# A gated attention and mixture block in float32: its attention sum taken from x ctx^T, with the stages reordered and unrolled

### What is the reference?

```python
def _L0_xattn_ref(inp_q, inp_k, inp_v, Wt, Wp, Wg, Wz, gn_w, gn_b):
    t = jnp.einsum('oc,bcd->bod', Wt, inp_v)
    p = jnp.einsum('oc,bcd->bod', Wp, inp_q)
    g = jnp.einsum('oc,bcd->bod', Wg, inp_k)
...
    att = jnp.sum(pg * gg, axis=-1, keepdims=True) * ATTN_SCALE
    x = (att * tg).reshape(b, c, d)
...
    y = jnp.einsum('goi,bgid->bgod', Wzg, xg).reshape(b, c, d)
...
    yn = ((yg - mu) * jax.lax.rsqrt(var + EPS)).reshape(b, c, d)
    return yn * gn_w[None, :, None] + gn_b[None, :, None] + residual

def _L0_ffn_ref(x, W_base, b_base, W_router, A_stack, B_stack):
    logits = xf @ W_router.T
    probs = jax.nn.softmax(logits, axis=-1)
    topk_p, topk_i = jax.lax.top_k(probs, TOP_K)
...
    h = jnp.einsum('nd,erd->ner', xf, A_stack)
    h = h * combine[..., None]
    lora_out = jnp.einsum('ner,eor->no', h, B_stack) * SCALING
    base_out = xf @ W_base.T + b_base
    out = base_out + lora_out

x = x + jnp.tanh(g_xattn[0]) * _L0_xattn_ref(_layernorm(x, axis=-1), ctx_4096, ctx_4096, ...)
x = x + jnp.tanh(g_ffn[0]) * _L0_ffn_ref(_layernorm(x, axis=-1), ...)
```

### Which lines change?

The sum over columns of (Wp xn)(Wg ctx) is taken in another order: S = x ctx^T (256 by 256) by two halves of the depth from copies of x and ctx that lie depth-major in device memory (`s_part`), then Wp S (`q_products`), then a row-wise product with Wg (`att_sum`). The scale of the layernorm is applied to S; its mean is taken out through one more column of S and a projection of the column sums of ctx (`gammas`). The depth-major copies are loaded beside x and ctx, and split into high and low parts in place of xn. The stages have a new order on every engine and all steps are unrolled. The residual is built in the buffer that x was loaded into (three of them, in turn), VectorE adds the scaled FFN to it from PSUM (`epilogue`), and the output is stored from there. The FFN weights come in twelve pieces over three buffers, not six over two.

```diff
+            def load_t(b, j):
+                if b == 1 and j < 2:
+                    sp.wait_ge(t_lo_first if by_vector(0, j) else t_lo, 1)
+                elif b >= 1:
+                    sp.wait_ge(t_lo, t_lo_count(b, j - 2) if j >= 2 else t_lo_count(b - 1, j + 2))
+                src = (ctx_t, x_t)[j % 2][b][:, j // 2 * KH:(j // 2 + 1) * KH, :]
+                sp.dma_start(t_place(b, j), src).then_inc(t_landed(b, j)[0], 16)
...
+                elif b >= 3:
+                    sp.wait_ge(stored[b % 3][t], 16 * (b // 3))
+                sp.dma_start(xb[b % 3][:, t, :], x_v[b][:, t, :]).then_inc(x_landed(b, t)[0], 16)
...
             def store(b, t):
-                sp.wait_ge(added, credited(T, b, t + 1))
-                sp.dma_start(out_v[b][:, t, :], fin).then_inc(stored, 16)
...
+            def t_low(b, j):
+                pool.wait_ge(t_hi, 4 * b + j + 1)
+                hi, lo = t_parts(b, j)
+                nc.gpsimd.tensor_tensor(lo, t_place(b, j), hi.bitcast(F32), ALU.subtract).then_inc(t_lo, 1)
...
-            def add(b, t):
-                pool.wait_ge(resid_ready, count(T, b, t + 1))
-                pool.wait_ge(banks_read, banks_read_by(b, t))
-                nc.gpsimd.tensor_tensor(fin, fin, resid[:, t, :], ALU.add).then_inc(added, 1)
+            def residual(b, t):
+                pool.wait_ge(x1s_ready, 2 * b + t + 1)
+                at = xb[b % 3][:, t, :]
+                nc.gpsimd.tensor_tensor(at, at, tf_bias[:, :], ALU.add).then_inc(resid_ready, 1)
...
+            for i in range(1, NB):
+                residual(i - 1, 0)
+                residual(i - 1, 1)
+                if i + 1 < NB:
+                    t_low(i + 1, 0)
+                    t_low(i + 1, 1)
                 rstd_group(i)
-                add(i - 1, 0)
+                if i + 1 < NB:
+                    c_low(i + 1, 0)
+                    c_low(i + 1, 1)
+                    t_low(i + 1, 2)
+                    t_low(i + 1, 3)
                 rstd_x1(i)
-                add(i - 1, 1)
...
+            def t_high(b, j):
+                landed, count = t_landed(b, j)
+                act.wait_ge(landed, count)
+                if b == 1 and j < 2:
+                    act.wait_ge(s_half, 1)
+                elif b >= 1 and j < 2:
+                    act.wait_ge(s_done, b)
+                elif b >= 1:
+                    act.wait_ge(s_half, b + 1)
+                nc.scalar.activation(t_parts(b, j)[0], t_place(b, j), ACT.Copy).then_inc(t_hi, 1)
+
+            def c_high(b, t):
+                act.wait_ge(c_loaded[t], 16 * (b + 1))
+                if b >= 1:
+                    act.wait_ge(y_done, 4 * b)
+                nc.scalar.activation(cs[0][:, t, :], c_raw[:, t, :], ACT.Copy, accum_out=csum[:, t:t + 1])\
+                    .then_inc(c_hi, 1)
+
+            def s_high(b):
+                act.wait_ge(s_done, b + 1)
+                act.wait_ge(x_rstd_ready, b + 1)
+                for m in range(T):
+                    nc.scalar.activation(s_in[0][:, m, :], s_bank[m][:, 0:CE], ACT.Copy, scale=x_rstd[:, m:m + 1])\
+                        .then_inc(s_hi_ready, 1)
...
+            def x1_shift(b, t):
+                act.wait_ge(gn_scale_ready, b + 1)
+                at = xb[b % 3][:, t, :]
+                nc.scalar.activation(at, at, ACT.Identity, bias=gn_shift[:, t:t + 1]).then_inc(x1s_ready, 1)
...
-            def finish(b, t):
-                act.wait_ge(fin_scalars_ready, count(1, b, 1))
-                act.wait_ge(stored, credited(16 * T, b, 16 * t))
-                act.wait_ge(ffn_done, count(T, b, t + 1))
...
+            def att_sum(b):
+                dve.wait_ge(gam_ready, b + 1)
+                for m in range(T):
+                    dve.wait_ge(q_done, 2 * b + m + 1)
+                    nc.vector.tensor_tensor_reduce(att_prod[:, m, :], q_bank[m][:, 0:CE], wg_e[:, m, :], 1.0, 0.0,
+                                                   ALU.mult, ALU.add, row_sums[:, m, 0:1]).then_inc(att_done, 1)
...
+            def epilogue(b, t, n):
+                if n == 0:
+                    dve.wait_ge(resid_ready, 2 * b + t + 1)
+                    dve.wait_ge(fin_ready, b + 1)
+                dve.wait_ge(ffn_done, 6 * b + 3 * t + n + 1)
+                at = xb[b % 3][:, t, part_cols(n)]
+                src = first_bank[t][:, BASE:WIDTH[0]] if n == 0 else rest_bank[n - 1][:, 0:WIDTH[n]]
+                nc.vector.scalar_tensor_tensor(at, src, fin_scale[:, t:t + 1], at, ALU.mult, ALU.add)\
+                    .then_inc(epi_done, 1)
...
+            def s_part(b, h):
+                x_parts, c_parts = (first_x, first_c) if b == 0 and h == 1 else (t_x, t_c)
+                for j in (2 * h, 2 * h + 1):
+                    if by_vector(b, j):
+                        pe.wait_ge(t_lo_first, t_lo_count(b, j))
+                    else:
+                        pe.wait_ge(t_lo, t_lo_count(b, j))
+                if h == 0 and b >= 1:
+                    pe.wait_ge(y_copied, 4 * b)
+                for m in range(T):
+                    last = steps_of(s_bank[m][:, 0:CE], x_parts,
+                                    lambda w, k: w[:, k - h * KH, m * P:(m + 1) * P],
+                                    c_parts, lambda v, k: v[:, k - h * KH, :],
+                                    range(h * KH, (h + 1) * KH), KD)
+                last.then_inc(s_done if h else s_half, 1)
+
+            def gammas(b):
+                pe.wait_ge(c_hi, 2 * b + 2)
+                if b == 0:
+                    pe.wait_ge(wg_t_loaded, 16)
+                if b >= 2:
+                    pe.wait_ge(epi_done, 6 * (b - 2) + 4)
+                for m in range(T):
+                    for k in range(T):
+                        last = nc.tensor.matmul(gam_bank[:, m:m + 1], wg_t[:, k, m * P:(m + 1) * P],
+                                                csum[:, k:k + 1], start=(k == 0), stop=(k == T - 1))
+                last.then_inc(gam_done, 1)
+
+            def q_products(b):
+                if b == 0:
+                    pe.wait_ge(wp_ready, 1)
+                pe.wait_ge(s_lo_ready, 2 * b + 2)
+                for m in range(T):
+                    if b >= 1:
+                        pe.wait_ge(xt_lo_ready, NQ * (b - 1) + 3 + m)
+                    steps_of(q_bank[m][:, 0:CE], w_p, lambda w, k: w[:, k, m * P:(m + 1) * P],
+                             s_in, lambda v, k: v[:, k, :], range(T), T).then_inc(q_done, 1)
...
-            def p_chunk(b, n):
-
-                chunk(w_p, xs, p_bank[n % 2][:, :], n).then_inc(p_done, 1)
-
-            def g_chunk(b, n):
-
-                chunk(w_g, cs, g_bank[n % 2][:, :], n).then_inc(g_done, 1)
-
-            def pair(b, n):
-                if n == 0:
-                    pe.wait_ge(x_lo_ready, count(T, b, T))
-                if n < 2:
-                    pe.wait_ge(banks_read, banks_read_by(b - 2, n))
...
+            def rest_chunk(b, t, n, ks=range(KD)):
+                if 0 in ks:
+                    w_ready(b, 4 * n + 3)
+                    if t == 1:
+                        pe.wait_ge(epi_done, 6 * b + n + 1)
+                    elif b + 1 < NB:
+                        pe.wait_ge(y_copied, 4 * (b + 1) + n)
+                    else:
+                        pe.wait_ge(epi_done, 6 * (b - 1) + 3 + n + 1)
+                ffn_steps(b, t, rest_bank[n - 1][:, 0:WIDTH[n]], n, ks)
...
-            def step(i, prepare):
-                transposes(i - 1, (0, 1))
-                pair(i, 2)
-                transposes(i - 1, (2, 3))
-                pair(i, 3)
-                y_products(i)
+            for i in range(1, NB + 1):
+                transposes(i - 1, 0)
+                transposes(i - 1, 1)
+                if 2 <= i < NB:
+                    s_part(i, 1)
+                transposes(i - 1, 2)
+                transposes(i - 1, 3)
+                if i < NB:
+                    gammas(i)
                 first_chunk(i - 1, 0)
-                sum_means(i, True)
+                if i < NB:
+                    q_products(i)
                 first_chunk(i - 1, 1)
...
+                y_product(i, 0)
+                hct_transpose(i - 1, 0)
+                y_product(i, 1)
+                y_product(i, 2)
+                hct_transpose(i - 1, 1)
+                y_product(i, 3)
+                rest_chunk(i - 1, 0, 1, range(0, 6))
+                sum_means(i)
+                rest_chunk(i - 1, 0, 1, range(6, 8))
+                loras(i - 1, 0, (0, 1))
+                rest_chunk(i - 1, 0, 2, range(0, 2))
                 sum_vars(i)
-                rest(i - 1, 0, True)
-                rest(i - 1, 1, True)
-                if prepare:
-                    pair(i + 1, 0)
-                    pair(i + 1, 1)
-
-            with pe.Fori(1, NB - 1) as i:
-                step(i, True)
-            step(NB - 1, False)
-            transposes(NB - 1, range(NQ))
-            first_chunk(NB - 1, 0)
-            first_chunk(NB - 1, 1)
```

(269 more changed lines are left out.)

920 lines of the change are left out of this document (329 added, 591 removed).

### Where does the old version spend its time?

The page is one execution under the profiler, slowest core; times in us unless marked ns, Lnnn a source line. Parts: engine busy times, 40 slices in busy tenths (PEclk is TensorE's granted clock), DMA queues, the critical chain, the costliest instruction groups (busy, mean ns, idle before and its releaser), DMA issues.

```text
span 443.8 us, 6020 instructions
## 1 busy us (share of the span) xinstructions
PE 396.4 (89%) x2056; PEld 365.6 (82%) x2056; DVE 290.4 (65%) x708; ACT 151.3 (34%) x236; POOL 163.1 (37%) x91
## 2 busy tenths in 40 slices
PE   2976399894998999899998999899998999999996
PEld 2854289784897988799897998899887998999996
DVE  3888989998688627972588428883488534470711
ACT  3535163333351335213351424312451323113211
POOL 1476432382652252502642233502634134002601
PEclk9988689996999999989998999989998999999999
DMA  7360425210600160003300070002500011001102
GB/s 267 138 240 1 142 95 178 107 48 5 233 0 1 47 236 0 0 0 143 140 0 0 0 271 12 0 0 78 206 0 0 0 48 47 1 0 49 47 2 95
DMA packets 12044, 31.94 MB, mean 72 GB/s; under 512 B 1536, under 2 KB 5760, under 8 KB 12032
## 3 DMA queue, kind: packets, MB, share of 16 engines
q1 hardware_dynamic: 11344, 31.50, 19.6%
q10 hardware_dynamic: 688, 0.30, 0.2%
HBM read 23.40 MB, written 8.39 MB: 72 GB/s over the span
## 4 chain that ended last, share of the span: by engine, by line
PE 67%; DVE 20%; issue 6%; ACT 3%; DMA 2%; POOL 2%; DVEq 0%; ACTq 0%
PE bank L973 57%; PE bank L1078 5%; PE bank L1019 3%; DVE fin_scale L768 3%; DVE xs_lo L668 2%; DVE gn_scale L732 1%; DVE gn_drop L733 1%; DMA x<-in_wz_t 1%; DVE w_ext_lo L822 1%; DMA late<-in_w_ext_t 1%; DVE y_stats L689 1%; DVE att L709 1%; DVE x_stats L648 1%; POOL x_rstd L361 1%; ACT y L483 1%
## 5 line engine op out<-in xcount | busy, mean ns | idle before, releaser
L973 PE MATMUL bank<-w_ext_hi,xt_hi 128*128 128x384 f32 (+1 forms) x384 | 135.3, 352 | 0.7 <-DVE xt_lo L762 0.7
L973 PE MATMUL bank<-w_ext_hi,xt_lo 128*128 128x384 f32 (+1 forms) x384 | 132.5, 345 | 0.0
L973 PE MATMUL bank<-w_ext_lo,xt_hi 128*128 128x384 f32 (+1 forms) x384 | 132.4, 345 | 0.0
L389 POOL TENSOR_TENSOR late<-late 128x1024 f32<-128x1024 f32 x15 | 36.4, 2428 | 114.3 <-ACT late L514 114.3
L973 PEld LDWEIGHTS bank<-w_ext_hi,xt_hi 128*128 128x128 f32 x384 | 74.1, 193 | 1.8 <-DVE xt_lo L762 0.9
L973 PEld LDWEIGHTS bank<-w_ext_hi,xt_lo 128*128 128x128 f32 x384 | 74.2, 193 | 0.3
L973 PEld LDWEIGHTS bank<-w_ext_lo,xt_hi 128*128 128x128 f32 x384 | 74.2, 193 | 0.0
L683 DVE CUSTOM_DVE_ANT_0 xn<-bank,xn 128x512 f32<-128x512 f32 x32 | 22.1, 691 | 57.6 <-ACT xn L478 56.3
L366 POOL TENSOR_TENSOR cs_lo<-ctx_raw,cs_hi 128x1024 fp32r<-128x1024 f32 x14 | 40.6, 2916 | 18.6 <-ACT cs_hi L466 18.4
L383 POOL TENSOR_TENSOR late<-x,tf_bias 128x1024 f32<-128x1024 f32 x16 | 38.0, 2395 | 8.0 <-DVE b_up_lo L822 7.5
L514 ACT ACTIVATE late<-bank,fin_shift,fin_scale 128x384 f32<-128x384 f32 (+1 forms) x45 | 25.4, 634 | 44.8 <-PE bank L1078 44.8
(11 more groups left out here) (112 smaller groups left out, 731.9 us busy)
## 6 DMA issues: line engine op xcount, KB each, us to landing
ctx_raw<-in_ctx SPq DMA_DIRECT2D x16, 512.0 KB, 5.9
x_raw<-in_x SPq DMA_DIRECT2D x16, 512.0 KB, 3.7
out<-late SPq DMA_DIRECT2D x15, 512.0 KB, 2.7
late<-in_w_ext_t SPq DMA_DIRECT2D x4, 768.0 KB, 4.4
late<-in_w_ext_t SPq DMA_DIRECT2D x2, 784.0 KB, 7.8
tf_bias<-in_b_base SPq DMA_DIRECT2D x1, 512.0 KB, 9.3
late<-in_b_stack_t SPq DMA_DIRECT2D x1, 512.0 KB, 3.6
out<-late SPq DMA_DIRECT2D x2, 192.0 KB, 2.0
```

What stands on the lines that cost most here:

```text
L389: nc.gpsimd.tensor_tensor(fin, fin, resid[:, t, :], ALU.add).then_inc(added, 1)
L973: last = nc.tensor.matmul(dst, w_at(weights[a], k), m_at(moving[c], k), start=(k == 0 and (a, c) == PARTS[0]), stop=(k == steps - 1 and (a ...
```

### How fast was the old version?

| what | value |
|---|---|
| time, median of 3 runs | 446.85 us (445.81, 446.85, 448.04) |
| span of the profiled execution, first to last instruction | 443.8 us |
| mean granted TensorE clock in it | 0.958 |
| TensorE matmuls busy (PE) | 396.4 us, 89% |
| TensorE weight loads busy (PEld, beside the matmuls) | 365.6 us, 82% |
| VectorE (DVE) busy | 290.4 us, 65% |
| GpSimd (POOL) busy | 163.1 us, 37% |
| ScalarE (ACT) busy | 151.3 us, 34% |
| DMA | 31.94 MB, mean 72 GB/s |
| chain that ended last | PE 67%, DVE 20%, issue 6% |

### What was expected?

The prediction took TensorE to bound the kernel where the change touches it. Savings of 29 + 18 + 3 = 50 us, less 6 us for new waits, gave 403 us, between 387 and 424 (faster 0.91, same 0.03, slower 0.06).

### Faster or slower?

Run time went up by 3.2%.

The changed kernel took 460.9 us (median of 4 runs, 458.66 to 462.93) against 447.4 us for the kernel before on the same chip: a ratio of 1.0318, 95% interval 1.0265 to 1.0371. It is slower by 3%, where 403 us had been forecast.

The account below looks back on a forecast made before the run.

Parts of the forecast that it names:

- 29 us saved by fewer columns in TensorE's products: TensorE's products per batch: 11.1 us become 7.5 us, saving 3.6 us a batch, 29 us in eight.
- 18 us by a better order of the stages: Steps: most of 3.5 us (2.03 us wait for VectorE, 1.5 us slow clock) comes back, about 18 us over seven.
- 3 us in the opening: Opening: TensorE is busy for only 10.96 of 20 us, but the change loads more there; only 3 us gained.
- 6 us given back for new waits: New waits cost 6 us: VectorE's epilogue holds PSUM banks, and GpSimd must deliver low halves of x and ctx in time.
- The other side: Slower result, chance 0.06: TensorE waits 8 us every step for low halves or banks, losing 64 us, ending near 460 us.

### Why was the prediction wrong?

The forecast was 403 us: 29 us saved by fewer columns in TensorE's products, 18 us by a better order of the stages, 3 us in the opening, and 6 us given back for new waits. The kernel took 460.9 us against 447.4 us before. The main cause is that GpSimd's work on SBUF blocks VectorE's small operations in every settled step: the new order starts the two low halves of ctx on GpSimd right behind the power (a reciprocal square root) that VectorE's next two operations wait for. With those two low halves moved to the end of GpSimd's list for the step, and two small powers forward, the kernel took 427.9 us, 33 us less. The second cause is a stall of 22.0 us in step 1.

**The saved work was sized about right.** The forecast put the new products at 7.5 us a batch in place of 11.1 us. Twelve of the 258-column matmuls start 0.122 us apart, and 24 others took 2.89 us, so 60 take 7.2 us; the one-column matmuls took 0.79 us, not 0.5. Together 8.0 us, a saving of 3.1 us instead of 3.6 us.

**The gain counted for the order came too, once the blocking was gone.** The forecast counted on most of the 2.0 us that TensorE waited in each step for the sum over variances and of 1.5 us of slow clock. With GpSimd's order mended a settled step takes 44.37 us against 50.88 us before: 6.5 us less, which is 3.1 + 2.0 + 1.5 within 0.1. TensorE is busy for all of a settled 50 us window, at a clock of 1.00. But the new order of the stages need not be what took that wait away. In the kernel before, `fin_scale`, two numbers per partition on VectorE, ran beside GpSimd's low halves of ctx in each of steps 2 to 6, and VectorE's work for the sum over variances follows it:

```profile
178.15 6.16 POOL L366 TENSOR_TENSOR cs_lo<-ctx_raw,cs_hi 128x1024 fp32r<-128x1024 f32 x2 [3.68 <-ACT cs_hi L466]
```

```profile
181.98 2.37 DVE L768 TENSOR_SCALAR fin_scale<-x_rstd,tg 128x2 f32<-128x2 f32 x1
```

In step 7 of that kernel, where no low halves of a next batch run, `fin_scale` took 0.18 us and TensorE did not wait for that sum at all; VectorE has less other work there too. In the changed kernel `fin_scale` takes 0.22 us. In the kernel before, `xn`, just ahead of `fin_scale` on VectorE, also took longer, 2.76 us against 0.81 us in step 1. By these numbers, as an estimate, the two together were held for some 4 us, more than the 2.0 us that TensorE waited. So that wait was probably the same blocking; no run changed GpSimd's order in the kernel before.

**The step that failed is the 6 us given back for new waits.** They stood for VectorE's epilogue holding PSUM banks and for GpSimd's low halves coming late, and no row gave their size. TensorE did wait for that epilogue, 3.4 us in each of six steps and 2.0 us in the last. But the epilogue was late because the two scale operations ahead of it took 2.36 and 2.33 us instead of 0.16 us each. The wait also costs clock: the 24 matmuls behind it, the first of them at a granted clock of 0.51, took 5.76 us where the same number later took 4.21 us. So 3.4 + 1.6 = 5.0 us a step went back, of the 6.5 us gained: 33 us over the kernel by the run with GpSimd's order mended, not 6. The forecast asked whether GpSimd would deliver its low halves in time, but not what they hold up on VectorE while they run. The kernel before held the warning: its `gn_scale` took 0.16 us in the settled steps, where GpSimd is idle at that moment, and 3.48 us at its longest, in the opening; and its `fin_scale`, at 2.37 us a step, makes 3% of the chain that ended last.

**A loss in step 1 was not priced at all.** The forecast counted 3 us of gain for the opening and nothing for new waits behind it. The opening came out equal (53.3 against 53.4 us), but the first step grew by 18 us, more than the whole loss of 13.5 us. The FFN weights now come in smaller pieces over three buffers, and the splitting of piece 4 stands in program order behind batch 0's and batch 1's statistics, so that nothing is loaded from 48 to 67 us, the queue of loads waits 27.2 us at one place for GpSimd's split, and TensorE later waits 22.0 us at one place. With the pieces split earlier, and GpSimd's order in the steps left as it was, the wait was 9.6 us and the kernel took 452.7 us. With both edits (the low halves of ctx later, the pieces earlier) it took 420.0 us, and with the gate of batch 0 kept clear of GpSimd as well 417.1 us.

**The other side was named, with the wrong cause.** The forecast's way to a slower result had TensorE wait 8 us in every step, for low halves or banks, and ended near 460 us. That the time came out nearly so is luck: 5 us a step came from the blocking of VectorE, and the rest from one stall in step 1.

Two things stay open. Of the 14 us between 417 and the forecast, 5.9 us are a wait in step 1, mostly for ScalarE's exponential, held by its program order. The rest was not tried; in that run the opening is 1.8 us longer than in the kernel before and the last step 2.2 us longer (43.7 against 41.5 us), where the forecast counted gains. And the effect of the unrolling alone was not measured.

### What carries over to other kernels?

When a change moves work on GpSimd, look up which VectorE operations will run at that moment, not how busy the two engines are: a tiny operation on the critical path then lasts as long as GpSimd's instruction. Put long GpSimd instructions where VectorE has nothing on the path: with GpSimd's order mended a small operation of VectorE, `x_var`, was held for 2.07 us in a settled step, and TensorE lost nothing by it. An instruction that lasts many times longer in one place of a trace than in another (0.16 and 3.48 us for `gn_scale`) is the sign to look for. A prologue that splits weights through a few buffers is a chain across several in-order engines; one statistic ahead of it in any of them stops the loads.

### What did the runs show of the hardware?

VectorE and GpSimd took turns instruction by instruction. In step 1 of the changed kernel four operations of VectorE's gate, 0.17 to 0.23 us with GpSimd idle, took 2.12, 2.27, 1.67 and 2.06 us, and the last three ended within 0.1 us of the end of a GpSimd instruction of about 2.3 us. The Trainium skill, "SBUF — State Buffer", section "SBUF: two separate sides", states that a VectorE instruction with two SBUF inputs and a GpSimd instruction that reads SBUF share one pair of ports, and that the one that starts first keeps it for its whole length. The traces agree: `gn_scale`, which began 0.07 us behind a low half of ctx, took 2.35 us. The Trainium skill, "SBUF — State Buffer", section "Who interferes with whom", adds that an instruction with one SBUF input outside the two-port modes is not held. The traces agree here too: the negation of a mean, at 219.91 us beside a GpSimd subtraction that began at 218.89 us and took 2.18 us, took 0.15 us. `combine`, with one tensor input and a scalar from SBUF, was held as well (2.06 against 0.23 us), and so was `fin_scale` in the kernel before (2.37 against 0.18 us); no trace shows in which mode they ran.
